# Layer 1's one-hots one step earlier, and all five one-hots of an entry on VectorE from two scalars each

## The chip, the cores and the metric

The kernel runs on one core of one Trainium2 chip. The metric is the device time of one launch in microseconds, as the median of several runs.

## The reference

The computation is a graph network of two stages on 12,500 nodes and 400,000 edges, which are sorted by `dst`. The first stage (called `L0_gnn` in the reference) holds two message passes, and the change concerns those two.

```python
w = relu(edge_attr @ w1 + b1) @ w2 + b2            # a matrix for every edge
msg_s = einsum('ei,eij->ej', x[dst], wa) * inv     # 16 numbers an edge
msg_v = einsum('ei,eij,ec->ejc', x[dst], wb, sh1)  # 12 numbers an edge
out = segment_sum(msg, src, N) / counts            # by src, which is random
...
msg = (path_a + path_b) * scale                    # second pass, from s0[dst], v0[dst]
node1 = segment_sum(msg, src, N) / counts
```

Both passes gather by `dst` and sum by `src`. The kernel calls them layer 0 and layer 1. Its layer 2 is the relational network that follows, with sums by `dst`; the change leaves it alone.

## The kernel before, in words

**Groups, turns and steps.** A pass goes over 625 groups of 640 edges (5 tiles of 128). Five groups make a turn, so there are 125 turns, and the place of a group in its turn is `u`. Each engine has a list of steps with lags (`pipelined`, L67): at its step s it works on group s minus lag, in the order of the list. Engines meet through semaphores alone, and each works its own list strictly in order.

**The messages.** ACT makes a selection matrix from the targets (`find_reads`, L1298 and L1302, tile `reads`). PE gathers the rows with it (`read_window`, L1224), ACT copies them out (`take_rows`, L1325). PE makes the edge matrices in two portions (`weights_first` with 2 tiles, `weights_second` with 3, both L1237), and VectorE (DVE in the profile) multiplies them by the rows (`multiply`, L1423, the portions have 640 and 960 elements) and sums up (`reduce`, L1440). Each message is then cut into three bf16 parts by turns: ACT `high` (L1332), DVE `without_high` (L1455), ACT `middle` (L1337), DVE `without_middle` (L1462), ACT `low` (L1342). POOL scatters the parts to a table in device memory, sorted into buckets of 256 nodes by `src` (`scatter`, L1192, 5 indirect DMAs a group).

**The entries.** Once enough groups lie in the table, the sums by `src` start, on the same engines: 28 turns (`OFFSET`) behind the messages, each turn takes 7 entries of 640 sorted edges. The list `TAKEN` gives them out to the five steps of a turn as 2, 1, 2, 1, 1. SP loads an entry (`load_sorted`, L1169, tile `got`). A one-hot of 128 edges by 256 nodes is needed for each of its 5 tiles (tile `which`), and they are made like this:

- ACT `relative` (L1361) adds the entry's offset (`entry_code`) to the five loaded codes, which gives the tile `code`.
- DVE `find_which` (L1489) makes four of the five one-hots: `span` (0 to 255, bf16) is compared with one column of `code`.
- ACT makes the fifth: `measure` (L1367, |span - code|, tile `far`) and `find_which` (L1374, relu(1 - far)).

PE multiplies them with the loaded parts (`sum_block`, L1282, 10 matmuls an entry), and DVE adds the result to `sums` (`add_block`, L1499; it reads its column from `entry_col` into a register first).

**The order of the work around the change.** The lags are these (28 turns are `after`):

```python
pipelined(pe, [(1, weights_first), (0, read_window), (1, weights_second), (OFFSET * U + 5, sum_block)])
pipelined(act, [(5, low), (4, high), (0, find_reads), (0, take_rows), (after + 3, relative), (4, address),
                (after + 3, measure), (4, middle), (after + 4, find_which)])
pipelined(dve, [(after + 6, add_block), (0, along_products), (3, without_middle), (0, along_sums), (1, reduce),
                (0, multiply_first), (after + 4, find_which), (2, without_high), (0, multiply_second)])
```

So in layer 1 the PE's `sum_block` takes the one-hots that DVE makes after `multiply_first` of the same round. A `sum_block` also waits until `add_block` has emptied its PSUM bank: in layer 0 for the entry step just before it (one bank), in layer 1 with its two banks for the last but one, except at u = 0, where it is the one just before (`free_since`). This wait shows in the profile as one on DVEq L1502.

A pass has three stretches: the first 28 turns have messages alone (**lean**), the next 97 have messages and entries (**dense**), and the last 28 have entries alone (**tail**).

Of the kernel before, what the change touches and what calls it, by code (L numbers as in the profile page):

```python
# [20 lines left out]
BF16 = mybir.dt.bfloat16  # L21
# [6 lines left out]
P = 128  # L28
# [3 lines left out]
G = 5  # L32
# [39 lines left out]
def need(eng, sem, value):  # L72

    if isinstance(value, int) and value <= 0:
        return
    eng.wait_ge(sem, value)
# [41 lines left out]
def build(nc, x, eaT, he, ev, indices, dst_cols, dst_first, meta, w1, b1, w2, bn0, bn1, ws, wa, basis, comp, out):  # L118
    ctx = ExitStack()
    with ctx:  # L120
        def sb(name, shape, dt=FP32, on=ctx):
            return on.enter_context(nc.sbuf_tensor(name, shape, dt))
# [12 lines left out]
        def sem(name, on=None):  # L135
            if on is None:
                return ctx.enter_context(nc.semaphore(name))
            if id(on) not in owned:
                owned[id(on)] = []
                on.callback(free_semaphores, on)  # L140
            owned[id(on)].append(nc.alloc_semaphore(name=name))
            return owned[id(on)][-1]
# [919 lines left out]
        def conv_pass(layer, semaphores, bucket_sems, sums):  # L1062
# [4 lines left out]
             ranked, rank_read, position_ready, _, in_ready, _, hidden_out, _, preset, hid_mm, hid_ready, w_done, mult_done,  # L1067
             _, msg_ready, _, _, dest_ready, _, _, turned, filled,
             reduced, _, measured, reads_ready, rows_mm, rows_taken, _, _, _) = semaphores
            sorted_in, code_ready, which_ready, far_ready, which_act, block_sums, block_added, entries_added = bucket_sems  # L1070
            gw = (NS, F0)[layer]
            ni, nj = ((NS, J), (J, NS))[layer]
            start = (NV, 0)[layer]
# [7 lines left out]
            ncols = 3 * nf + (layer == 0)  # L1081
            banks = ((0, 0, 0, 0, 0), (0, 1, 0, 1, 0))[layer]
            free_since = ((0, 0, 0, 0, 0), (0, 2, 1, 1, 1))[layer]
            on_dve, on_act = range(0, G - 1), G - 1
            dests = (3, 2)[layer]
            with ExitStack() as st:
                name = lambda s: f"{s}_{layer}w"
# [18 lines left out]
                way = sb(name("way"), [P, U, G, 3], on=st)  # L1106
                got = sb(name("got"), [P, V, G, width], on=st)
                got_parts = got[:].bitcast(BF16)
                code = sb(name("code"), [P, V, G], on=st)
                far = sb(name("far"), [P, V, SPAN], BF16, on=st)  # L1110
                which = sb(name("which"), [P, V, G, SPAN], BF16, on=st)
                if layer == 0:
                    feat = sb(name("feat"), [P, U, GE], on=st)
# [87 lines left out]
                def _(pe):  # L1201
# [69 lines left out]
                    def sum_block(turn, u):  # L1271
                        batch = turn * U + u
                        need(pe, block_added, batch - free_since[u])
                        for v in TAKEN[u]:
                            need(pe, sorted_in[v], 16 * (turn + 1))
                            need(pe, which_ready, turn * V + v + 1)
                            need(pe, which_act, turn * V + v + 1)
                            pe.sem_inc(passed)
                            for h in range(2):
                                at = ((v - TAKEN[u][0]) * 2 + h) * ncols  # L1280
                                for g in range(G):
                                    mm = nc.tensor.matmul(ps_block[:, banks[u], at:at + ncols], which[:, v, g, h * P:(h + 1) * P],  # L1282
                                                          got_parts[:, v, g, 0:ncols], start=g == 0, stop=g == G - 1)
                        mm.then_inc(block_sums, 1)
# [7 lines left out]
                def _(act):  # L1292
# [61 lines left out]
                        nc.scalar.activation(payload[:, u, :, width - 2], codes[:, bass.ds(n * G, G)],  # L1354
                                             ACT.Copy).then_inc(dest_ready, 1)

                    def relative(turn, u):
                        for v in TAKEN[u]:
                            need(act, sorted_in[v], 16 * (turn + 1))
                            need(act, which_ready, turn * V + v - V + 1)  # L1360
                            nc.scalar.activation(code[:, v, :], got[:, v, :, width - 2], ACT.Identity,  # L1361
                                                 bias=entry_code[:, bass.ds(turn * V + v, 1)]).then_inc(code_ready, 1)

                    def measure(turn, u):
                        for v in TAKEN[u]:
                            need(act, code_ready, turn * V + v + 1)
                            nc.scalar.activation(far[:, v, :], span[:], ACT.Abs, bias=code[:, v, on_act:on_act + 1],  # L1367
                                                 scale=-1.0).then_inc(far_ready, 1)

                    def find_which(turn, u):  # L1370
                        need(act, block_sums, turn * U + u - U + 1)
                        for v in TAKEN[u]:
                            need(act, far_ready, turn * V + v + 1)
                            nc.scalar.activation(which[:, v, on_act, :], far[:, v, :], ACT.Relu, bias=ones[:, 0:1],  # L1374
                                                 scale=-1.0).then_inc(which_act, 1)
                    need(act, preset, presets)
                    after = OFFSET * U
                    if layer == 0:
                        pipelined(act, [(6, low), (5, high), (0, find_reads), (1, relu_first), (1, take_rows), (after + 3, relative),
                                        (5, address), (after + 3, measure), (1, relu_second), (5, middle), (after + 4, find_which)])  # L1380
                    else:
                        pipelined(act, [(5, low), (4, high), (0, find_reads), (0, take_rows), (after + 3, relative), (4, address),
                                        (after + 3, measure), (4, middle), (after + 4, find_which)])

                @block.vector
                def _(dve):
# [97 lines left out]
                    def find_which(turn, u):  # L1484
                        need(dve, block_sums, turn * U + u - U + 1)
                        for v in TAKEN[u]:
                            need(dve, code_ready, turn * V + v + 1)
                            for g in on_dve:
                                ins = nc.vector.tensor_scalar(which[:, v, g, :], span[:], code[:, v, g:g + 1], None, ALU.is_equal)  # L1489
                            ins.then_inc(which_ready, 1)  # L1490

                    def add_block(turn, u):
# [11 lines left out]
                    if layer == 0:  # L1504
                        pipelined(dve, [(after + 6, add_block), (3, vectors), (1, multiply_first), (4, without_middle), (after + 4, find_which),
                                        (1, multiply_second), (0, find_member), (1, pick_rank), (3, without_high), (2, reduce), (1, place)])
                    else:
                        pipelined(dve, [(after + 6, add_block), (0, along_products), (3, without_middle), (0, along_sums), (1, reduce),
                                        (0, multiply_first), (after + 4, find_which), (2, without_high), (0, multiply_second)])
                    flat = sums[:].rearrange("p h b f -> p (h b) f")  # L1510
                    dve.wait_ge(entries_added, ENTRIES)
                    nc.vector.tensor_tensor(flat[:, :, nf:2 * nf], flat[:, :, 2 * nf:3 * nf], flat[:, :, nf:2 * nf], ALU.add).then_inc(entries_added, 1)
# [6 lines left out]

        def bucket_semaphores(layer, st):  # L1520
            return ([sem(f"sorted_in{v}_s{layer}", st) for v in range(V)],
                    *(sem(f"{what}_s{layer}", st) for what in ("code_ready", "which_ready", "far_ready", "which_act",
                                                               "block_sums", "block_added", "entries_added")))

        def node_semaphores(layer, st):
# [270 lines left out]
```

## Time and profile before

| | |
|---|---|
| runs | 14855.57 us median of 3 (14854.53 to 14862.04) |
| the profiled execution's own time | 14851.04 us |
| its span | 14849.2 us |
| busy | PE 10017.7, weight loads 5823.3, DVE 10943.5, ACT 7260.7, POOL 9027.3 us |
| mean granted TensorE clock | 0.841 |

The page divides the span into stretches by what each engine does: a setup of about 340 us, layer 0 up to about 5.1 ms, layer 1 up to about 10.8 ms, layer 2 for the rest. DVE is busy for nine tenths or more of nearly all slices of layer 0, for six tenths in layer 1. Busy time alone doesn't tell which engine limits a stretch; for that the waits are read, stretch by stretch.

### The profile page before, as it was taken

The page shows a single profiled execution, that of the slowest core. Times are in us where ns is not written, and L with a number is a line of the kernel's source. Part 1 is how long each engine was busy: PE and PEld are TensorE (multiplying, and loading weights), DVE is VectorE, ACT ScalarE, POOL GpSimd, SP SyncE. Part 2 cuts the span into 40 slices and gives each one's busy share as a digit, 9 for nine tenths or more (in the row PEclk, how much of TensorE's full clock was granted, in tenths as well). Part 3 has the DMA queues.
Part 4 walks back from the last instruction along what each step waited for, and adds up shares of the span by engine and source line. Part 5 has one row for each costly group of instructions (what it writes and reads, how often), then busy time and mean ns, then how long its engine had stood idle before and what let it go on. Part 6 is the DMA issues. An engine that isn't in the chain of part 4 may idle for free. (4 is left out here: it accounts for less than half of the span.)

```text
span 14849.2 us, 332398 instructions
## 1 busy us (share of the span) xinstructions
PE 10017.7 (67%) x70369; PEld 5823.3 (39%) x70370; DVE 10943.5 (74%) x24695; ACT 7260.7 (49%) x20881; POOL 9027.3 (61%) x9389
## 2 busy tenths in 40 slices
PE   3888777877775367655555555555357777777776
PEld 2545555555554244333333333333223333333332
DVE  7889999999997566666666666666667777777776
ACT  0656777777776444444444444444633333333332
POOL 0777666666663077655555555555157777777775
PEclk9999999999997588777777777777578888888887
DMA  1333333333332233222222222222122222222221
GB/s 73 90 87 101 103 103 103 103 102 103 103 103 76 58 64 61 58 52 52 52 52 52 52 53 52 53 52 52 38 41 40 40 40 40 40 40 40 40 40 31
DMA packets 1487782, 942.28 MB, mean 63 GB/s; under 512 B 780995, under 2 KB 1395115, under 8 KB 1486267
## 3 DMA queue, kind: packets, MB, share of 16 engines
q1 hardware_dynamic: 1187672, 796.44, 23.0%
q0 software_dynamic: 300000, 144.60, 5.5%
q8 instruction: 41, 0.67, 0.0%
q14 instruction: 69, 0.57, 0.0%
HBM read 729.67 MB, written 210.18 MB: 63 GB/s over the span
## 5 line engine op out<-in xcount | busy, mean ns | idle before, releaser
L1192 POOL DMA_INDIRECT sorted<-payload_1w,dest_1w x3125 | 3012.9, 964 | 2299.7 <-ACT payload_1w L1342 1475.5
L1192 POOL DMA_INDIRECT sorted<-payload_0w,dest_0w x3125 | 3034.5, 971 | 1301.4 <-issue 819.7
L761 POOL DMA_INDIRECT rows_2w<-x_tab,idx_2w x3125 | 2956.8, 946 | 1345.5 <-issue 952.5
L1237 PE MATMUL ps_w_1w<-w_sb,hid_1w 128*128 128x320 f32 x6250 | 2806.9, 596 | 215.9 <-DVE prod_1w L1423 195.9
L810 PE MATMUL ps_w_2w<-rel_parts,onehot_2w 128*128 128x272 bf16 x9375 | 1927.6, 323 | 990.9 <-DVE prod_2w L1005 934.3
L1237 PE MATMUL ps_w_0w<-w_sb,hid_0w 128*128 128x320 f32 x6250 | 2056.8, 461 | 339.3 <-DVE prod_0w L1423 271.6
L1237 PEld LDWEIGHTS ps_w_1w<-w_sb,hid_1w 128*128 128x128 f32 x6250 | 1483.5, 258 | 822.3 <-issue 392.2
L1282 PE MATMUL ps_block_1w<-got_1w,which_1w 128*128 128x48 bf16 x8750 | 419.4, 202 | 2017.4 <-DVE which_1w L1489 1354.6
L871 ACT ACTIVATE in_window_2w<-distance_2w,ones 128x640 f32<-128x640 f32 x625 | 517.3, 828 | 2314.7 <-PE ps_sum_2w L826 2314.5
L1005 DVE TENSOR_TENSOR prod_2w<-ps_w_2w,rows_2w 128x544 f32<-128x544 f32 x1250 | 1032.1, 861 | 605.0 <-DMA rows_2w<-x_tab,idx_2w 590.2
L1325 ACT ACTIVATE rows_1w<-ps_in_1w 128x160 f32<-128x160 f32 x625 | 189.7, 303 | 2627.0 <-PE ps_in_1w L1224 2558.4
L810 PEld LDWEIGHTS ps_w_2w<-rel_parts,onehot_2w 128*128 128x128 bf16 x9375 | 725.9, 105 | 1891.5 <-DVE prod_2w L1005 1064.5
L1462 DVE TENSOR_TENSOR low_rest_1w<-rest_1w,payload_1w 128x80 f32<-128x80 f32 x625 | 151.5, 242 | 1756.8 <-ACT payload_1w L1337 1751.2
L826 PE MATMUL ps_sum_2w<-in_window_2w,msg_2w 128*32 128x128 f32 x6250 | 1438.5, 318 | 5.1 <-DVE msg_2w L1041 5.1
L1237 PEld LDWEIGHTS ps_w_0w<-w_sb,hid_0w 128*128 128x128 f32 x6250 | 1106.8, 193 | 766.7 <-DVE prod_0w L1423 435.6
L1423 DVE TENSOR_TENSOR prod_0w<-ps_w_0w,rows_0w 128x640 f32<-128x640 f32 x1250 | 1230.8, 985 | 18.8 <-PE ps_w_0w L1237 18.7
L1282 PEld LDWEIGHTS ps_block_1w<-got_1w,which_1w 128*128 128x128 bf16 x8750 | 348.9, 108 | 2281.1 <-issue 2278.0
L1423 DVE TENSOR_TENSOR prod_1w<-ps_w_1w,rows_1w 128x640 f32<-128x640 f32 x1250 | 1226.3, 981 | 2.7 <-PE ps_w_1w L1237 2.7
L1440 DVE TENSOR_REDUCE msg_1w<-prod_1w 128x80 f32<-128x1600 f32 x625 | 1130.3, 1809 | 0.0
L1440 DVE TENSOR_REDUCE msg_0w<-prod_0w 128x100 f32<-128x1600 f32 x625 | 1130.0, 1808 | 0.0
L866 ACT ACTIVATE distance_2w<-places,from_first_2w 128x128 f32<-128x128 f32 x3125 | 981.2, 389 | 119.7 <-DVEq L924 30.0
L1208 PE MATMUL ps_in_0w<-feat_0w,w_sb 128*96 128x320 f32 x2500 | 910.1, 447 | 102.9 <-ACT rows_0w L1325 94.2
(301 smaller groups left out, 16666.7 us busy)
## 6 DMA issues: line engine op xcount, KB each, us to landing
got_0w<-sorted SPq DMA_DIRECT2D x875, 120.0 KB
targets_0w<-short SPq DMA_DIRECT2D x625, 160.0 KB
targets_1w<-short SPq DMA_DIRECT2D x625, 160.0 KB
types_2w<-short SPq DMA_DIRECT2D x625, 160.0 KB
feat_0w<-eaT SPq DMA_DIRECT2D x625, 120.0 KB
hidden<-hid_0w SPq DMA_DIRECT2D x625, 120.0 KB
hid_1w<-hidden SPq DMA_DIRECT2D x625, 120.0 KB
got_1w<-sorted SPq DMA_DIRECT2D x875, 65.0 KB, 1.8
```

Of the source, the lines that this page charges most:

```text
L761: nc.gpsimd.indirect_dma_start(out=rows[:, u, g, :], out_offset=None, in_=table, in_offset=bass.IndirectOffsetOnAxis(ap=idx[:, u, frm, g:g ...
L810: mm = nc.tensor.matmul(ps_w[:, g, 0:wcols], onehot[:, u, g * P:(g + 1) * P], rel_parts[:, k, :], start=k == 0, stop=k == 2)
L826: mm = nc.tensor.matmul(ps_sum[0:fw, u % 3, 0:P], msg[:, u, g, start:start + fw], in_window[:, u, g, :], start=g == 0, stop=g == G - 1)
L866: ins = nc.scalar.activation(distance[:, g * P:(g + 1) * P], places[:], ACT.Abs, bias=from_first[:, bass.ds(n * G + g, 1)], scale=-1.0)
L871: nc.scalar.activation(in_window[:, u].rearrange("p g r -> p (g r)"), distance[:], ACT.Relu, bias=ones[:, 0:1], scale=-1.0).then_inc(same_ ...
L1005: nc.vector.tensor_tensor(prod[:, RING[u], g0:g1, :].rearrange("p g (j i) -> p g j i", i=ni), ps_w[:, g0:g1, 0:wcols].rearrange("p g (j i) ...
L1192: nc.gpsimd.indirect_dma_start(out=table, out_offset=bass.IndirectOffsetOnAxis(ap=dest[:, u, g:g + 1], axis=0), in_=payload[:, u, g, :], i ...
L1208: nc.tensor.matmul(ps_in[0:DH, 0:GE // 2], w1_sb[:], feat[:, u, c * (GE // 2):(c + 1) * (GE // 2)], start=True, stop=True).then_inc(hid_mm, 1)
L1237: mm = nc.tensor.matmul(ps_w[:, g, 0:W], hid[:, u, g * P:(g + 1) * P], w2_sb[:, layer, :], start=True, stop=True)
L1282: mm = nc.tensor.matmul(ps_block[:, banks[u], at:at + ncols], which[:, v, g, h * P:(h + 1) * P], got_parts[:, v, g, 0:ncols], start=g == 0 ...
L1423: nc.vector.tensor_tensor(prod[:, RING[u], g0:g1, :].rearrange("p g (j i) -> p g j i", i=ni), ps_w[:, g0:g1, 0:W].rearrange("p g (j i) -> ...
L1440: nc.vector.reduce_sum(msg[:, u, :, 0:nj], prod[:, RING[u]].rearrange("p g (j i) -> p g j i", i=ni), AX.X).then_inc(msg_ready if layer == ...
```

## The change

In both layers ACT no longer takes part in the one-hots: `relative`, `measure` and ACT's `find_which` are gone, with the tiles `code` and `far` and three semaphores. DVE's `find_which` waits for the loaded entry itself and makes all five one-hots, each with one instruction: `span` minus the entry's offset (first scalar, one number a partition) is compared with the loaded code (second scalar, one number a partition). In layer 1 alone, the step has lag 3 in place of 4. In layer 0 the lag stays 4.

```diff
-            on_dve, on_act = range(0, G - 1), G - 1
...
-                code = sb(name("code"), [P, V, G], on=st)
-                far = sb(name("far"), [P, V, SPAN], BF16, on=st)
...
                             need(pe, which_ready, turn * V + v + 1)
-                            need(pe, which_act, turn * V + v + 1)
...
-                    def relative(turn, u):
-                        for v in TAKEN[u]:
-                            need(act, sorted_in[v], 16 * (turn + 1))
-                            need(act, which_ready, turn * V + v - V + 1)
-                            nc.scalar.activation(code[:, v, :], got[:, v, :, width - 2], ACT.Identity,
-                                                 bias=entry_code[:, bass.ds(turn * V + v, 1)]).then_inc(code_ready, 1)
...
                     if layer == 0:
-                        pipelined(act, [(6, low), (5, high), (0, find_reads), (1, relu_first), (1, take_rows), (after + 3, relative),
-                                        (5, address), (after + 3, measure), (1, relu_second), (5, middle), (after + 4, find_which)])
+                        pipelined(act, [(6, low), (5, high), (0, find_reads), (1, relu_first), (1, take_rows),
+                                        (5, address), (1, relu_second), (5, middle)])
                     else:
-                        pipelined(act, [(5, low), (4, high), (0, find_reads), (0, take_rows), (after + 3, relative), (4, address),
-                                        (after + 3, measure), (4, middle), (after + 4, find_which)])
+                        pipelined(act, [(5, low), (4, high), (0, find_reads), (0, take_rows), (4, address),
+                                        (4, middle)])
...
                         for v in TAKEN[u]:
-                            need(dve, code_ready, turn * V + v + 1)
-                            for g in on_dve:
-                                ins = nc.vector.tensor_scalar(which[:, v, g, :], span[:], code[:, v, g:g + 1], None, ALU.is_equal)
+                            need(dve, sorted_in[v], 16 * (turn + 1))
+                            for g in range(G):
+                                ins = nc.vector.tensor_scalar(which[:, v, g, :], span[:], entry_code[:, bass.ds(turn * V + v, 1)],
+                                                              got[:, v, g, width - 2:width - 1], ALU.subtract, ALU.is_equal)
                             ins.then_inc(which_ready, 1)
...
                     else:
                         pipelined(dve, [(after + 6, add_block), (0, along_products), (3, without_middle), (0, along_sums), (1, reduce),
-                                        (0, multiply_first), (after + 4, find_which), (2, without_high), (0, multiply_second)])
+                                        (0, multiply_first), (after + 3, find_which), (2, without_high), (0, multiply_second)])
```

PE's and SP's instructions and their order stay as they are. On DVE, at the start of the dense loop of layer 1 (the first row here is the product of `multiply_first`, the last that of `multiply_second`), there stood before:

```order
L1423 TENSOR_TENSOR prod_1w<-ps_w_1w,rows_1w 128x640
L76 ISA x2
L1489 TENSOR_SCALAR which_1w<-span,code_1w 128x256 x4
L76 REGISTER_ALU x2
L1455 TENSOR_TENSOR rest_1w<-msg_1w,payload_1w 128x80
L76 REGISTER_ALU
L1423 TENSOR_TENSOR prod_1w<-ps_w_1w,rows_1w 128x960
```

and there stands now:

```order
L1400 TENSOR_TENSOR prod_1w<-ps_w_1w,rows_1w 128x640
L76 ISA x2
L1466 ISA
L1466 TENSOR_SCALAR which_1w<-span,entry_code,got_1w 128x256 x5
L1466 ISA
L1466 TENSOR_SCALAR which_1w<-span,entry_code,got_1w 128x256 x5
L76 REGISTER_ALU x2
L1432 TENSOR_TENSOR rest_1w<-msg_1w,payload_1w 128x80
```

An entry has five one-hots in place of four, and at this place of the loop the step has two entries in place of one: it is the next step's work, a step earlier.

On ACT, in the same loop, from the copy of the gathered rows on, there stood before (a step with one entry; the copy of the middle parts, L1337, comes behind the last row):

```order
L1325 ACTIVATE rows_1w<-ps_in_1w 128x160
L76 REGISTER_ALU
L1361 ISA
L1361 ACTIVATE code_1w<-got_1w,entry_code 128x5
L1353 ISA
L1353 ACTIVATE dest_1w<-dest_all 128x5
L1354 ISA
L1354 ACTIVATE payload_1w<-codes 128x5
L76 REGISTER_ALU
L1367 ACTIVATE far_1w<-span,code_1w 128x256
```

and there stands now, down to the middle parts (L1333, which was L1337) and the next low parts:

```order
L1321 ACTIVATE rows_1w<-ps_in_1w 128x160
L1349 ISA
L1349 ACTIVATE dest_1w<-dest_all 128x5
L1350 ISA
L1350 ACTIVATE payload_1w<-codes 128x5
L1333 ACTIVATE payload_1w<-rest_1w 128x5x16
L1338 ACTIVATE payload_1w<-low_rest_1w 128x5x16
```

Nothing of the entries is left on ACT, and the middle parts follow the addresses at once.

## Rows read from the trace of the kernel before

**Rows 1.** Windows: layer 0 dense, layer 1 lean, layer 1 dense; busy by engine, PE clock.

```profile
1250.00:4630.00 3380.00, 2699.06 (x21851) 1799.78 (x21848) 3220.05 (x7664) 2453.36 (x7284) 2344.24 (x2411) 0.98 0.39 103
5300.00:6050.00 750.00, 524.02 (x2996) 305.76 (x2995) 504.52 (x835) 331.75 (x964) 568.96 (x594) 0.82 0.33 62
6060.00:10430.00 4370.00, 2577.91 (x18644) 1665.39 (x18643) 2692.33 (x6695) 1893.65 (x5836) 2321.18 (x2404) 0.77 0.25 52
```

**Rows 2.** Waits in 6100 to 10400 us (layer 1 dense): total us, times, longest.

```profile
DVE low_rest_1w L1462 <- ACT payload_1w L1337: 1516.3, 470, 5.2
...
PE ps_block_1w L1282 <- DVE which_1w L1489: 1181.2, 462, 4.2
...
PE ps_block_1w L1282 <- DVEq L1502: 561.6, 95, 6.6
```

**Rows 3.** Waits in 2000 to 4500 us (layer 0 dense), those of DVE.

```profile
DVE msg_0w L1447 <- DVE sums_0w L1499: 88.6, 354, 0.3
...
DVE low_rest_0w L1462 <- ACT payload_0w L1337: 9.0, 24, 0.4
```

**Rows 4.** Timeline of layer 1 dense: start us, us, engine, line; a step with u = 0.

```profile
8024.81 1.65 DVE L1489 TENSOR_SCALAR which_1w<-span,code_1w 128x256 bf16<-128x256 bf16 x8
...
8026.37 0.23 DVE L1455 TENSOR_TENSOR rest_1w<-msg_1w,payload_1w 128x80 f32<-128x80 f32 x1
8026.52 1.15 DVE L1423 TENSOR_TENSOR prod_1w<-ps_w_1w,rows_1w 128x960 f32<-128x960 f32 x1
...
8027.59 0.24 DVE L1499 TENSOR_TENSOR sums_1w<-ps_block_1w,sums_1w 128x96 f32 x1
8028.08 0.22 DVE L1406 TENSOR_TENSOR turn_prod_1w<-rows_1w,way_1w 128x60 f32<-128x60 f32 x1 [0.24 <-DVE sums_1w L1499]
8028.23 0.96 PE L1282 MATMUL ps_block_1w<-got_1w,which_1w 128*128 128x48 bf16 x20 [6.55 <-DVEq L1502]
...
8029.01 2.48 PE L1237 MATMUL ps_w_1w<-w_sb,hid_1w 128*128 128x320 f32 x4
8031.29 0.61 PE L1224 MATMUL ps_in_1w<-window_1w,reads_1w 128*128 128x32 bf16 x15
...
8032.21 0.30 ACT L1361 ACTIVATE code_1w<-got_1w,entry_code 128x5 f32<-128x5 f32 x1
...
8032.61 0.49 ACT L1367 ACTIVATE far_1w<-span,code_1w 128x256 bf16<-128x256 bf16 x1
8033.01 0.25 ACT L1337 ACTIVATE payload_1w<-rest_1w 128x80 bf16<-128x80 f32 x1
...
8033.39 0.24 DVE L1462 TENSOR_TENSOR low_rest_1w<-rest_1w,payload_1w 128x80 f32<-128x80 f32 x1 [5.09 <-ACT payload_1w L1337]
```

**Rows 5.** Timeline of layer 1 lean: the same chain from PE's `weights_first` on.

```profile
5706.23 1.34 PE L1237 MATMUL ps_w_1w<-w_sb,hid_1w 128*128 128x320 f32 x4 [0.43 <-DVE prod_1w L1423]
...
5708.83 0.24 DVE L1462 TENSOR_TENSOR low_rest_1w<-rest_1w,payload_1w 128x80 f32<-128x80 f32 x1 [1.31 <-issue]
```

**Rows 6.** One-hots of layers 0 and 1 on DVE: count, ns min/median/max, first and last start.

```profile
L1489 DVE TENSOR_SCALAR which_0w<-span,code_0w x3500: 266/279/517, 1245.1 to 5077.7; 128x256 bf16<-128x256 bf16 x195
...
L1489 DVE TENSOR_SCALAR which_1w<-span,code_1w x3500: 266/279/509, 6054.0 to 10783.8; 128x256 bf16<-128x256 bf16 x195
```

**Rows 7.** The scatters of layers 0 and 1 on POOL, same columns.

```profile
L1192 POOL DMA_INDIRECT sorted<-payload_0w,dest_0w x3125: 952/958/1187, 375.9 to 4663.8; - x196
L1192 POOL DMA_INDIRECT sorted<-payload_1w,dest_1w x3125: 952/958/1191, 5180.3 to 10461.6; - x196
```

**Rows 8.** Timeline of the setup: L363 has one scalar from memory, the others none.

```profile
4.51 0.21 DVE L347 TENSOR_SCALAR not_before<-diff_i 128x128 bf16<-128x128 int32 x1
...
24.09 0.55 DVE L363 TENSOR_SCALAR minus_node<-first,lane 128x625 f32<-128x625 int32 x1
24.55 1.78 DVE L364 TENSOR_SCALAR len<-work 128x3125 f32<-128x3125 f32 x1
```

**Rows 9.** A bf16 comparison with a constant, by line: count, busy us, mean ns.

```profile
L530 DVE TENSOR_SCALAR member<-bucket 128x3125 bf16<-128x3125 bf16 x49 | 47.3, 967 | 0.0
```

More of the change, by code:

```diff
@@ L1069, in conv_pass @@
              reduced, _, measured, reads_ready, rows_mm, rows_taken, _, _, _) = semaphores
-            sorted_in, code_ready, which_ready, far_ready, which_act, block_sums, block_added, entries_added = bucket_sems
+            sorted_in, which_ready, block_sums, block_added, entries_added = bucket_sems
             gw = (NS, F0)[layer]
@@ L1355, in address @@
                                              ACT.Copy).then_inc(dest_ready, 1)
-                    def relative(turn, u):
-                        for v in TAKEN[u]:
-                            need(act, sorted_in[v], 16 * (turn + 1))
-                            need(act, which_ready, turn * V + v - V + 1)
-                            nc.scalar.activation(code[:, v, :], got[:, v, :, width - 2], ACT.Identity,
-                                                 bias=entry_code[:, bass.ds(turn * V + v, 1)]).then_inc(code_ready, 1)
[L1364 to L1375, printed above, removed]
                     need(act, preset, presets)
@@ L1521, in bucket_semaphores @@
             return ([sem(f"sorted_in{v}_s{layer}", st) for v in range(V)],
-                    *(sem(f"{what}_s{layer}", st) for what in ("code_ready", "which_ready", "far_ready", "which_act",
+                    *(sem(f"{what}_s{layer}", st) for what in ("which_ready",
                                                                "block_sums", "block_added", "entries_added")))
```

## The prediction
> **What bounds the kernel now.** I read the windows first. Each row gives the length, then busy time of PE, weight loads, DVE, ACT and POOL, then the granted clock. In layer 0's dense stretch DVE is busy for 3220 of 3380 us [rows 1]. What is left is the pause behind `add_block`, 88.6 us of 2500; for ACT's parts DVE waits 9.0 us [rows 3]. So layer 0 is bound by VectorE. POOL ran 2411 scatters there, 482.2 groups, which gives 7.01 us a step and 35.05 us a turn.
>
> In layer 1's dense stretch 2404 scatters in 4370 us make 9.09 us a step and **45.45 us a turn**, although no engine is busy for more than 62% [rows 1]. The waits tell why [rows 2]. In 4300 us (94.6 turns) DVE waits 1516 us for ACT's middle parts, 16.0 us a turn; PE waits 1181 us for DVE's one-hots and 562 us (95 times, once a turn) for `add_block`. That is a ring: DVE multiplies and makes the one-hots; PE stands at `sum_block` until they are there, then makes the next weights and gathers the next rows; ACT, in order, copies those rows, works on the codes, and only then copies the middle parts that DVE stands for. DVE's own work is thus 45.45 - 16.0 = **29.45 us a turn**.
>
> The lean stretch is bound by POOL: 594 scatters in 750 us [rows 1], 6.31 us a step, 31.6 a turn. This is the floor of any turn with messages.
>
> **The change, part by part.**
>
> *The fifth one-hot on DVE.* Eight one-hots take from 8024.81 to 8026.37 [rows 4], 0.195 us each. Seven more a turn make 7 x 0.195 = 1.37 us. In layer 0, where nothing hides DVE, this costs 97 x 1.37 = **+133 us**. The Trainium skill, "VectorE: DVE Perf Modes", section on the TRN2 errata, has 58 cycles plus a quarter of the elements for such an instruction, by which I estimate 122 cycles or 127 ns and +86 us; the row is longer, and the sum goes by the row.
>
> *The second scalar from memory.* No row shows an instruction with two. One costs something: a comparison of 128 elements with a constant takes 0.21 us, 3125 fp32 elements take 1.78 [rows 8], so fp32 costs 0.524 ns an element on top of 0.143 us. With one scalar from memory 625 elements take 0.55 us [rows 8], where 0.47 would be expected. In bf16 the slope is (967 - 143) / 3125 = 0.264 ns [rows 9], so 256 elements would take 0.211 us; with one scalar they take 0.279 [rows 6]. One such scalar costs 0.07 us. For the second I take 0, since 0.07 us looks like one read's delay ahead of the stream, in which a second read can lie; the other end is 0.07 again. A gain is excluded, as nothing is taken from the instruction. L363 already has two operations and keeps its rate, so the second operation is free.
>
> *ACT's three instructions go.* In layer 0 they hide behind DVE: 0. In layer 1 `relative` and `measure` stand in the ring: 8032.21 to 8032.41 and 8032.61 to 8033.01 [rows 4], 0.6 us an entry.
>
> *Lag 3 in layer 1.* PE's `sum_block` now finds its one-hots made a step before. The 1181 us of rows 2 vanish, and PE starts the next weights as soon as `multiply_first` is done. From there to DVE's `without_middle` the ring takes 5708.83 - 5706.23 = 2.60 us with a quick PE [rows 5]. With a slow one it is 8033.39 - 8029.01 - 0.6 = 3.78 us [rows 4]: there four passes of weights take 2.28 us in place of 1.18, at the lower of TensorE's two clocks (1.2 for 2.4 GHz) after 6.55 us of idling; the mean granted clock of this stretch is 0.77, of the lean one 0.82 [rows 1]. In that time DVE has one-hots (0.98 for one entry, 1.95 for two), `without_high` 0.15, `multiply_second` 1.07, `add_block` 0.49 (some 0.9 for two) and 0.15 [rows 4], 2.8 to 4.2 us. So four of the five steps lose nothing at the quick clock, and together 1.6 us at the slow one.
>
> *What is late next.* At u = 0 PE waits for `add_block` of the step before, which DVE does at the beginning of the very step whose middle parts hang on that PE work. Chain [rows 4]: 8027.59 `add_block`, 8028.23 `sum_block`, 8029.01 weights, 8031.29 rows, 8033.39 `without_middle`: 5.80 us, less ACT's 0.6 = 5.2. DVE has 0.64 us of work in it (two steps of 0.49 and 0.15), so 4.56 us of waiting remain once a turn; 3.5 if the weights go at the quick clock.
>
> A turn of layer 1 is then 29.45 + 1.37 + 4.56 = 35.4, plus 0 to 1.6 in the other steps; I take **36.0** (34.3 to 37.0). The gain is 97 x (45.45 - 36.0) = **-917 us**.
>
> *DVE's wait for the loaded entry.* Queued behind it are `without_high` and `multiply_second`. SP issues the load in its step one later, but SP's step waits only for PE's work of five groups earlier, so I count 0. The lean stretches and layer 2 have no one-hots: 0.
>
> *Tails.* They last from the last scatter to the last one-hot: 414 us in layer 0, 322 in layer 1 [rows 6, 7]. Seven one-hots more a turn make at most 28 x 1.37 = +38 us each; ACT's hand-over and the lag give some back. I take +20 for both (-40 to +76).
>
> Sum: 133 - 917 + 20 = -764 us on the execution's 14851, so 14087; the median of the runs stands 5 us above it: **14,090 us**. With the bounds of the turn and the tails, and the second scalar free, 13,870 to 14,245.
>
> **The rivals.**
>
> *The second scalar costs a second 0.07 us.* Layer 0: 35 one-hots x 0.068 x 97 = +231. Layer 1 as much, less what the small waits cover, +190. Tails +67. Time **14,580**. For it: one scalar does cost that [rows 6, 8, 9]. Against it: reads can overlap. Chance 0.27.
>
> *Only ACT's share comes off the ring*, since PE is then held elsewhere. Turn 45.45 - 7 x 0.6 + 1.37 = 42.6, time **14,730**. Against it: PE's wait for the one-hots is named in 462 steps [rows 2]. Chance 0.07.
>
> *The wait at u = 0 isn't there*, and POOL's 31.6 us bounds the turn: -1343 + 153, time **13,665**. Against it: 95 waits on DVEq with a mean of 5.9 us [rows 2]. Chance 0.05.
>
> *POOL is slowed by VectorE's one-hots.* If the 35 one-hots of a turn held POOL for all of their 0.195 us, its turn would be 31.6 + 6.8 = 38.4 us, above DVE's 36.4 in layer 0 and above 36.0 in layer 1: +194 and +233 us, time **14,520**. Against it: a scatter takes 958 ns without one-hots (568.96 / 594), 972 and 966 with 28 a turn [rows 1]. The Trainium skill, "SBUF — State Buffer", under Terms, says that the two engines take turns at a shared pair of ports, the loser blocked for the whole instruction; by that rule it would go like this, and the trace shows 14 ns of it. Chance 0.04.
>
> *Slower than before: the new form loses the fast rate.* Place: the 35 one-hots of every turn, in both layers. At the product's rate, 960 elements in 1.07 us [rows 4], 256 elements take 0.29 us in place of 0.07 (256 x 0.264 ns), some 0.2 us more each. Layer 0: +679. Layer 1: 7.0 more a turn, less the small waits, so its gain falls by about 600. Tails about +270. Time **15,640**. It decides from about 94 ns on, since each ns costs 97 x 35 x 2 plus the tails, 8.2 us. Against it: L363 keeps its rate with two operations and one scalar from memory. Chance 0.04.
>
> **How the numbers follow.** The forecast has the rest, 0.53. The range of 8 in 10 takes in the forecast with its bounds, the second scalar and the shared port, and leaves out the others: 13,850 to 14,620. Some 0.2% (30 us) is what a measurement of this kernel can tell from no change. Faster: all but the last rival and a little of the turn's unknowns, 0.95; same 0.01; slower 0.04.
>
> **What would show it.** In the profile after, layer 0 dense has 36.4 us a turn, layer 1 dense near 36, and DVE stays the busiest. A one-hot takes 0.28 us (with the second scalar's price 0.35). PE's wait for `which_1w` is gone; DVE waits for `payload_1w` about once a turn, some 4.5 us; DVEq waits stay at one a turn; the granted clock of layer 1 rises over 0.77. The prediction is wrong if a one-hot takes over 0.3 us, if DVE waits for the loaded entries, or if layer 1's turn is outside 34.3 to 37.0 us.

## The result and the profile after

The changed kernel takes **14519.99 us**, the median of 4 runs (14519.56 to 14522.14), against 14855.05 us before (4 runs): ratio 0.9774, 95% interval 0.9757 to 0.9791. That is 335 us less, where the forecast had 765 less and 14,090 us. The first rival, with a price on the second scalar, gave 14,580. The profiled execution took 14522.14 us with a span of 14520.3.

The windows of after, for the same three stretches and with the same columns as [rows 1]:

```profile
1250.00:4980.00 3730.00, 2847.16 (x21819) 1892.24 (x21818) 3554.20 (x8325) 1792.99 (x5264) 2338.89 (x2407) 0.95 0.36 93
5700.00:6440.00 740.00, 518.83 (x2949) 303.01 (x2948) 498.58 (x825) 323.73 (x941) 561.62 (x586) 0.82 0.31 62
6460.00:10050.00 3590.00, 2312.20 (x18682) 1568.81 (x18679) 3014.54 (x7371) 1289.64 (x3831) 2353.43 (x2408) 0.84 0.34 64
```

The scatters count the turns, 25 to each. Layer 0 has 2407 in 3730 us, **38.74 us a turn** (35.05 before, 36.4 forecast). Layer 1 has 2408 in 3590 us, **37.27 us a turn** (45.45 before, 36.0 forecast). The lean stretch is what it was, 6.31 us a step. So both dense stretches miss the forecast in the same direction, by 2.3 and 1.3 us a turn. What they share is the 35 one-hots a turn.

The tiles of after (count, ns min/median/max, first and last start), against [rows 6, 7]:

```profile
L1466 DVE TENSOR_SCALAR which_0w<-span,entry_code,got_0w x4375: 327/342/564, 1241.8 to 5483.2; 128x256 bf16<-128x256 bf16 x199
...
L1466 DVE TENSOR_SCALAR which_1w<-span,entry_code,got_1w x4375: 327/341/556, 6452.5 to 10453.8; 128x256 bf16<-128x256 bf16 x199
```

```profile
L1189 POOL DMA_INDIRECT sorted<-payload_0w,dest_0w x3125: 952/958/1191, 374.0 to 5017.9; - x196
L1189 POOL DMA_INDIRECT sorted<-payload_1w,dest_1w x3125: 952/958/1166, 5586.1 to 10082.5; - x196
```

A one-hot has a median of **342 ns** where it had 279. The same rows give the bill by stretch: the main part runs from the first scatter to the last, the tail from there to the last one-hot.

| us | main, layer 0 | tail | main, layer 1 | tail |
|---|---|---|---|---|
| before | 4287.9 | 413.9 | 5281.3 | 322.2 |
| after | 4643.9 | 465.3 | 4496.4 | 371.3 |
| difference | +356 | +51 | -785 | +49 |
| forecast | +133 | +20 for both tails | -917 | |

The differences make -329, which is that of the profiled executions (14522.14 - 14851.04).

The waits of after in 6100 to 10000 us, layer 1 (total us, times, longest), against [rows 2]:

```profile
PE ps_w_1w L1234 <- DVE prod_1w L1400: 905.7, 674, 2.2
...
DVE low_rest_1w L1439 <- ACT payload_1w L1333: 515.5, 195, 4.5
PE ps_block_1w L1278 <- DVEq L1480: 422.2, 94, 4.5
```

PE's wait for `which_1w` (1181 us before) is gone from the rows. DVE's wait for the middle parts has fallen, but these 515.5 us are not all dense: the first one-hot of layer 1 starts at 6452.5, and 82.3 us of the wait fall in the lean stretch before it. In the window of the dense stretch alone, 6460 to 10050 us, it is

```profile
DVE low_rest_1w L1439 <- ACT payload_1w L1333: 437.4, 141, 4.5
```

which over 96.3 turns is **4.5 us a turn** (16.0 before). The wait for `add_block` has stayed: 94 times, 4.5 us each. PE now waits for VectorE's products instead, which is how it looks when VectorE is the engine that sets the pace. No row names a wait of DVE for a loaded entry.

The timeline of after in 8000 to 8042 us (start, us, engine), with the one-hots of two entries and a step with u = 0, against [rows 4]:

```profile
8004.69 2.65 DVE L1466 TENSOR_SCALAR which_1w<-span,entry_code,got_1w 128x256 bf16<-128x256 bf16 x10
...
8007.25 0.23 DVE L1432 TENSOR_TENSOR rest_1w<-msg_1w,payload_1w 128x80 f32<-128x80 f32 x1
...
8034.58 0.25 DVE L1477 TENSOR_TENSOR sums_1w<-ps_block_1w,sums_1w 128x96 f32 x1
...
8035.06 0.22 DVE L1383 TENSOR_TENSOR turn_prod_1w<-rows_1w,way_1w 128x60 f32<-128x60 f32 x1 [0.24 <-DVE sums_1w L1477]
...
8035.22 0.96 PE L1278 MATMUL ps_block_1w<-got_1w,which_1w 128*128 128x48 bf16 x20 [4.49 <-DVEq L1480]
...
8036.00 2.48 PE L1234 MATMUL ps_w_1w<-w_sb,hid_1w 128*128 128x320 f32 x4
8038.27 0.61 PE L1221 MATMUL ps_in_1w<-window_1w,reads_1w 128*128 128x32 bf16 x15
...
8039.39 0.26 ACT L1333 ACTIVATE payload_1w<-rest_1w 128x80 bf16<-128x80 f32 x1
8039.77 0.24 DVE L1439 TENSOR_TENSOR low_rest_1w<-rest_1w,payload_1w 128x80 f32<-128x80 f32 x1 [4.49 <-ACT payload_1w L1333]
```

Ten one-hots take 8007.25 - 8004.69 = 2.56 us, 0.256 each, where they took 0.195: **0.061 us more each**. The chain of u = 0 is the one that the forecast wrote down: from `add_block` at 8034.58 to `without_middle` at 8039.77 are 5.19 us (5.2 forecast), and DVE stands for 4.49 of them (4.56 forecast).

### The profile page after: what moved, and what is told of

Its sections match the earlier page's. It is cut to its first block and busy times, and to the rows that moved or that the text cites. A ratio compares the mean times of both kernels' runs of the same rounds, so it can differ in the third digit from the quotient of the medians.

```text
span 14520.3 us, 322656 instructions
## 1 busy us (share of the span) xinstructions
PE 9875.0 (68%) x70369; PEld 5814.2 (40%) x70370; DVE 11796.7 (81%) x26445; ACT 5538.3 (38%) x15631; POOL 9054.3 (62%) x9389
## 5 line engine op out<-in xcount | busy, mean ns | idle before, releaser
L1234 PE MATMUL ps_w_1w<-w_sb,hid_1w 128*128 128x320 f32 x6250 | 2544.4, 549 | 1049.1 <-DVE prod_1w L1400 1043.3
L1234 PE MATMUL ps_w_0w<-w_sb,hid_0w 128*128 128x320 f32 x6250 | 2137.0, 475 | 608.4 <-DVE prod_0w L1400 549.4
L1234 PEld LDWEIGHTS ps_w_1w<-w_sb,hid_1w 128*128 128x128 f32 x6250 | 1361.9, 236 | 1662.4 <-DVE prod_1w L1400 1190.9
L1466 DVE TENSOR_SCALAR which_1w<-span,entry_code,got_1w 128x256 bf16<-128x256 bf16 x4375 | 1180.6, 357 | 61.1 <-DVE sums_1w L1477 61.1
L1466 DVE TENSOR_SCALAR which_0w<-span,entry_code,got_0w 128x256 bf16<-128x256 bf16 x4375 | 1179.9, 352 | 60.3 <-DVE sums_0w L1477 57.9
L1308 ACT ACTIVATE hid_0w<-ps_in_0w,b_sb 96x320 f32<-96x320 f32 x1250 | 651.1, 521 | 1379.9 <-PE ps_in_0w L1205 1268.2
L1205 PE MATMUL ps_in_0w<-feat_0w,w_sb 128*96 128x320 f32 x2500 | 950.0, 464 | 105.5 <-ACT rows_0w L1321 98.0
L1022 DVE TENSOR_REDUCE msg_2w<-prod_2w 128x85 f32<-128x1360 f32 x625 | 974.5, 1559 | 0.0
```

Of the source, the lines that this page charges most:

```text
L1022: nc.vector.reduce_sum(msg[:, u, :, 0:nj], prod[:, RING[u]].rearrange("p g (j i) -> p g j i", i=ni), AX.X).then_inc(msg_ready if layer == ...
L1205: nc.tensor.matmul(ps_in[0:DH, 0:GE // 2], w1_sb[:], feat[:, u, c * (GE // 2):(c + 1) * (GE // 2)], start=True, stop=True).then_inc(hid_mm, 1)
L1234: mm = nc.tensor.matmul(ps_w[:, g, 0:W], hid[:, u, g * P:(g + 1) * P], w2_sb[:, layer, :], start=True, stop=True)
L1466: ins = nc.vector.tensor_scalar(which[:, v, g, :], span[:], entry_code[:, bass.ds(turn * V + v, 1)], got[:, v, g, width - 2:width - 1], AL ...
```

## The experiments

Theory A: the forecast's steps hold, and the miss is the second scalar from memory. Rivals: the second operation costs it, or the address of the offset that is held in a register, or where the scalars lie; and for layer 1, that something other than the one-hots takes the time. Each run below is one execution beside the kernel before on the same chip, unless it says otherwise. The kernel before took from 14848.83 to 14871.07 us on these chips, so a difference of some 20 us between runs on different chips is not told from the times alone; there the rows by stretch decide.

**Which part does what.** First the two parts of the change apart: the new one-hots with layer 1 still at lag 4, and lag 3 in the kernel before.

```diff
-                                        (0, multiply_first), (after + 3, find_which), (2, without_high), (0, multiply_second)])
+                                        (0, multiply_first), (after + 4, find_which), (2, without_high), (0, multiply_second)])
```

> The change with layer 1's one-hots left at lag 4: only the form of the one-hots changes. Theory A (the lag gives the gain, the form costs): layer 0 and the tails lose what they lost in the change (+358 and +100 us), and layer 1's dense turn keeps the ring through the one-hots: 45.45 us, less ACT's 0.6 us for each of 7 entries (4.2), plus DVE's longer one-hots (37.27 - 45.45 + 16.0 - 4.9 = about +2.9 more own work), so some 44 us; time 15,150 to 15,300 us. Rival B (ACT's three instructions were what held layer 1): the gain of layer 1 stays whatever the lag, 14,520 to 14,600 us.

Measured: 15200.11 us (before 14848.83), **351 us slower**. The waits of this kernel in 6500 to 9900 us:

```profile
PE ps_block_1w L1278 <- DVE which_1w L1466: 979.2, 383, 3.4
...
DVE low_rest_1w L1439 <- ACT payload_1w L1333: 869.0, 383, 4.5
```

Without the lag the ring stays: PE stands for the one-hots 383 times. Layer 1's main part is only 128 us shorter than before (5153.4 us), as ACT's share comes off the ring and longer one-hots come on.

```diff
-                                        (0, multiply_first), (after + 4, find_which), (2, without_high), (0, multiply_second)])
+                                        (0, multiply_first), (after + 3, find_which), (2, without_high), (0, multiply_second)])
```

(this one in the kernel before)

> The kernel before with lag 3 for DVE's find_which in layer 1 and nothing else: ACT still makes code, far and the fifth one-hot. Theory A: layer 0 and both tails as before; in layer 1 the wait for the one-hots is gone, the chain at u = 0 keeps ACT's 0.6 us (5.8 - 0.64 = 5.2 us), and the other steps lose 0 to 3 us a turn: 29.45 + 5.2 + 0 to 3 = 34.7 to 37.7 us a turn in place of 45.45, which gives 13,810 to 14,100 us. Rival B: ACT's share has to go too, the turn stays above 41 us and the time above 14,400 us.

Measured: 14029.15 us, **820 us faster**, the whole of it in layer 1 (main part 4467.7). Its window there:

```profile
6400.00:9300.00 2900.00, 1828.38 (x15188) 1237.13 (x15186) 2194.34 (x5444) 1548.19 (x4749) 1874.54 (x1946) 0.86 0.32 64
```

That is 2900 / (1946 / 25) = 37.26 us a turn, the same as after, although here ACT still makes its share ahead of `middle` and DVE only four one-hots. So the lag gives all of the change's gain. On top of it the new one-hots cost 14520 - 14029 = 491 us.

**What in the new one-hot costs.** Three kernels change one operand of the same instruction. Two leave the entry's offset out of the comparison, the other takes the first entry's offset for all; the number of one-hots is the same.

```diff
-                                ins = nc.vector.tensor_scalar(which[:, v, g, :], span[:], entry_code[:, bass.ds(turn * V + v, 1)],
+                                ins = nc.vector.tensor_scalar(which[:, v, g, :], span[:], 0.0,
```

> The change with the constant 0 in place of the entry's offset as first scalar (the offset is left out of the comparison): two operations, one scalar from memory, all else equal. Theory A (the second scalar from memory costs 0.06 us): a one-hot comes every 0.195 us as before the change, not 0.256; layer 0 dense falls by 35 x 0.061 = 2.1 us a turn (-207 us), layer 1 by 1.3 to 2.1 us a turn (-126 to -207), the tails by some 60; time 14,030 to 14,130 us. Rival C (the second operation costs it): 14,520 us and 0.256 us a one-hot.

Measured: 13970.49 us, **550 us less than after**, and some 60 less than the expectation's lower end. The tile of this kernel and a step of its timeline:

```profile
L1466 DVE TENSOR_SCALAR which_0w<-span,got_0w x4375: 266/279/503, 1242.6 to 5205.1; 128x256 bf16<-128x256 bf16 x199
```

```profile
8015.50 2.04 DVE L1466 TENSOR_SCALAR which_1w<-span,got_1w 128x256 bf16<-128x256 bf16 x10
...
8017.46 0.23 DVE L1432 TENSOR_TENSOR rest_1w<-msg_1w,payload_1w 128x80 f32<-128x80 f32 x1
```

The subtraction is still in the instruction (of the constant 0), and it is back at 279 ns and 0.196 us from one to the next. The second operation is free; the operand from memory is what costs. The Trainium skill, "VectorE: DVE Perf Modes", section "Mode 4×_2P — both tricks at once", has the first operation in every other slice of the pipeline and the second in those between. By that a second operation takes no time of its own, and the trace agrees: 279 ns with one [rows 6] and with two.

```diff
-                                ins = nc.vector.tensor_scalar(which[:, v, g, :], span[:], entry_code[:, bass.ds(turn * V + v, 1)],
+                                ins = nc.vector.tensor_scalar(which[:, v, g, :], span[:], entry_code[:, 0:1],
```

> The change with the first scalar read from a fixed column of entry_code in place of the one that a register gives (so every entry uses the first entry's offset): two operations, two scalars from memory, no address from a register. Theory A (any second scalar from memory costs 0.06 us): 14,520 us within 20, a one-hot every 0.256 us. Rival D (the address that comes from a register costs it): 14,030 to 14,130 us, a one-hot every 0.195 us.

Measured: 14491.76 us, 28 less than after, a little outside the expected 20. The tile:

```profile
L1466 DVE TENSOR_SCALAR which_0w<-span,entry_code,got_0w x4375: 327/341/564, 1244.7 to 5469.8; 128x256 bf16<-128x256 bf16 x199
```

This kernel and the one with the constant ran on the same chip and differ by a column at a fixed address against the constant: **521 us** for the second scalar alone. By stretches it is 231 us in layer 0, 227 in layer 1, 35 and 31 in the tails. The address held in a register adds some 30 us to that; by stretches they lie in layer 0 (12) and in layer 1's tail (20). In that tail a row names them, the pause between `add_block` and the next one-hots, first in after (10083 to 10453 us), then in this kernel (10070 to 10420 us):

```profile
DVE which_1w L1466 <- DVE sums_1w L1477: 59.8, 136, 0.8
```

```profile
DVE which_1w L1466 <- DVE sums_1w L1477: 41.6, 136, 0.4
```

So each of these pauses is 0.13 us longer with the address in a register. The last of the three takes both scalars from one column of `got`:

```diff
-                                ins = nc.vector.tensor_scalar(which[:, v, g, :], span[:], entry_code[:, bass.ds(turn * V + v, 1)],
+                                ins = nc.vector.tensor_scalar(which[:, v, g, :], span[:], got[:, v, g, width - 2:width - 1],
```

> The change with both scalars read from the same column of got (span - code compared with code; the offset is left out of the comparison), so that there are two reads of one address and none whose address a register gives. Theory A (each read from memory is paid for in turn, wherever it lies): 0.34 us each, one every 0.256 us, time as e5_static_offset, 14,490 us within 20. Rival (it is the second place in memory that costs): 0.28 us each, 13,970 us.

Measured: 14486.46 us (before 14855.11), and the tile:

```profile
L1466 DVE TENSOR_SCALAR which_0w<-span,got_0w x4375: 327/341/563, 1243.2 to 5466.3; 128x256 bf16<-128x256 bf16 x199
```

So it isn't where the second scalar lies, nor that it lies in another tile: the same number twice costs as much, 516 us against the kernel with the constant.

**The forecast's own case, with all the work done.** ACT keeps `relative` but makes it last in its list, behind `middle`; DVE makes all five one-hots from `code` with one scalar; lag 3 in layer 1.

```diff
-                                        (4, middle)])
+                                        (4, middle), (after + 3, relative)])
...
-                            need(dve, sorted_in[v], 16 * (turn + 1))
+                            need(dve, code_ready, turn * V + v + 1)
                             for g in range(G):
-                                ins = nc.vector.tensor_scalar(which[:, v, g, :], span[:], entry_code[:, bass.ds(turn * V + v, 1)],
-                                                              got[:, v, g, width - 2:width - 1], ALU.subtract, ALU.is_equal)
+                                ins = nc.vector.tensor_scalar(which[:, v, g, :], span[:], code[:, v, g:g + 1], None, ALU.is_equal)
```

> The change with ACT's relative kept (behind middle in both lists): DVE makes all five one-hots from code, with one scalar from memory and one operation; lag 3 in layer 1. Theory A: the price of the second scalar is gone, a one-hot comes every 0.195 us, and what is left is the forecast's own case: layer 0 +133 us against the kernel before, layer 1's dense turn near 36.0 us; as e3_one_scalar (13970 us) or a little over it, 13,950 to 14,100 us. Rival (moving all five to DVE costs more than their own durations, for instance through POOL): above 14,200 us.

Measured: **13979.17 us** (before 14855.11). Its windows, layer 0 and layer 1, and DVE's wait in the second:

```profile
1300.00:4500.00 3200.00, 2507.67 (x20008) 1666.92 (x20006) 3057.72 (x7632) 1762.98 (x5439) 2119.18 (x2205) 0.98 0.38 99
6400.00:9300.00 2900.00, 1894.28 (x16028) 1275.22 (x16028) 2416.41 (x6336) 1206.49 (x3867) 1992.29 (x2056) 0.87 0.35 68
```

```profile
DVE low_rest_1w L1446 <- ACT payload_1w L1334: 361.2, 87, 4.5
```

Layer 0 has 36.28 us a turn (36.4 forecast), layer 1 35.26 (36.0 forecast). In layer 1 the 2900 us are 82.2 turns, so DVE waits 4.39 us a turn, and 35.26 - 4.39 = 30.87 is its own work, where the forecast had 29.45 + 1.37 = 30.82. The 87 waits in 82 turns say that the wait at u = 0 is nearly the only one: the 0.6 us that the forecast laid on top for the other steps doesn't exist. By stretches, against before: +116 in layer 0, -1003 in layer 1, +14 in the tails. Against this kernel, after has **+240 in layer 0, +218 in layer 1 and +86 in the tails: 544 us for the second scalar and its address** (541 by the medians), of which the fixed-address kernel puts some 520 down to the scalar. In layer 0 that is 2.46 us a turn: 35 x 0.061 = 2.14, 0.13 for the address held in a register, and 0.2 that no row names.

**The wait at u = 0.** It comes from the two banks of PSUM: with five entry steps to a turn they can't alternate over the turn's end. In layer 1 the entries are now given to four of the five steps, so that each `sum_block` waits for the last `add_block` but one.

```diff
-            banks = ((0, 0, 0, 0, 0), (0, 1, 0, 1, 0))[layer]
-            free_since = ((0, 0, 0, 0, 0), (0, 2, 1, 1, 1))[layer]
+            banks = ((0, 0, 0, 0, 0), (0, 1, 0, 1))[layer]
+            taken = (TAKEN, ((0, 1), (2,), (3, 4), (5, 6), ()))[layer]
+            steps = (U, U - 1)[layer]
+            free_since = (0, 1)[layer]
...
-                        batch = turn * U + u
-                        need(pe, block_added, batch - free_since[u])
-                        for v in TAKEN[u]:
+                        if not taken[u]:
+                            return
+                        need(pe, block_added, turn * steps + u - free_since)
+                        for v in taken[u]:
```

(the counts of the other functions go the same way)

> The change, with layer 1's seven entries of a turn given out as 2, 1, 2, 2, 0, so that its two PSUM banks alternate over the turns as well and no sum_block waits for the add_block just before it. Theory A (the once-a-turn wait at u = 0, 4.9 us of 37.27 in the profile after, is this bank's): DVE's wait for the middle parts falls under 1 us a turn, the dense turn of layer 1 to 32.5 to 33.5 us, POOL's floor being 31.6; time 14,050 to 14,150 us. Rival (the wait is PE's own lateness and shows up elsewhere): the turn stays above 35.5 us, time above 14,350 us.

Measured: 14211.36 us (before 14871.07, median of 7), 309 less than after, some 60 over the expectation's upper end. Its window and wait in layer 1:

```profile
6400.00:9300.00 2900.00, 2054.90 (x16486) 1378.24 (x16486) 2669.17 (x6482) 1158.91 (x3410) 2079.64 (x2143) 0.80 0.36 70
```

```profile
DVE low_rest_1w L1443 <- ACT payload_1w L1337: 89.6, 174, 1.7
```

The turn falls to 33.83 us. Of the 4.5 us of waiting about 1 a turn is left, in small pieces (174, at most 1.7 us). PE's wait for `add_block`, once a turn before, is in no row of this window. The edit also moves an entry from the fifth step to the fourth; that this row is gone shows that the bank is what gave way. The same edit on the kernel with the lag alone:

> Only the lag of the change (as e2_lag_alone, 14029 us), with the entries on four of five steps as in e6. e2's dense turn was 37.2 us, 7.0 of it DVE's wait for the middle parts. Theory A: 4.5 to 5 of these go, POOL's 31.6 becomes the floor; turn 32 to 33, time 13,520 to 13,620 us. Rival: as for e6, above 13,850 us.

Measured: 13696.59 us, 33.96 us a turn in layer 1, nearly 80 over the expectation's upper end. DVE's wait in 6400 to 9000 us tells why:

```profile
DVE low_rest_1w L1468 <- ACT payload_1w L1341: 330.4, 236, 2.8
```

The 2600 us are 76.6 turns, which share these 330.4 us, 4.3 each. ACT's `relative` and `measure` still stand ahead of the `middle` that DVE waits for. Taking them behind it is one line:

```diff
-                        pipelined(act, [(5, low), (4, high), (0, find_reads), (0, take_rows), (after + 3, relative), (4, address),
-                                        (after + 3, measure), (4, middle), (after + 4, find_which)])
+                        pipelined(act, [(5, low), (4, high), (0, find_reads), (0, take_rows), (4, address),
+                                        (4, middle), (after + 3, relative), (after + 3, measure), (after + 4, find_which)])
```

> e7 with ACT's relative and measure of layer 1 behind middle in its list, so that they are out of the ring. Theory A: what DVE still waits for the middle parts goes (0.6 us an entry), the turn comes down to POOL's 31.6 to 32.0; 30 to 100 us less than e7. Rival (POOL bounds e7 already): the same as e7 within 15 us.

Measured: 13492.91 us, **204 less**, twice what was expected at most. Window and wait, 6400 to 9000 us:

```profile
6400.00:9000.00 2600.00, 1921.86 (x15933) 1250.12 (x15929) 2298.44 (x5717) 1661.19 (x4978) 1978.21 (x2041) 0.85 0.39 75
```

```profile
DVE low_rest_1w L1468 <- ACT payload_1w L1341: 137.3, 233, 1.7
...
POOL sorted L1195 <- issue: 613.1, 2012, 0.3
```

The turn is 2600 / (2041 / 25) = 31.85 us, next to POOL's 31.6 of the lean stretch. POOL's scatters and the pauses in which it waits for nothing named fill 1978 + 613 = 2591 of the 2600 us; its wait for ACT's parts, 195 us in the kernel before this edit, is gone. Layer 1 has come to the floor of its scatters, with the fifth one-hot still on ACT.

**The opposite of the change, in layer 0.** There VectorE is the bound, so it gets less: ACT makes two of the five one-hots, VectorE three.

```diff
-            on_dve, on_act = range(0, G - 1), G - 1
+            on_dve, on_act = (range(0, G - 2), range(0, G - 1))[layer], (range(G - 2, G), range(G - 1, G))[layer]
...
-                            nc.scalar.activation(which[:, v, on_act, :], far[:, v, :], ACT.Relu, bias=ones[:, 0:1],
-                                                 scale=-1.0).then_inc(which_act, 1)
+                            for k, g in enumerate(on_act):
+                                ins = nc.scalar.activation(which[:, v, g, :], far[:, v % 4, k, :], ACT.Relu, bias=ones[:, 0:1], scale=-1.0)
+                            ins.then_inc(which_act, 1)
```

> e8 with two of the five one-hots of layer 0 on ACT and three on DVE. By the same arithmetic that priced the fifth one-hot on DVE: DVE's turn in layer 0 loses 7 x 0.195 = 1.37 us (35.05 to 33.7), ACT's gains 7 x 0.8 = 5.6 (25.4 to 31.0 busy); 97 x 1.37 = 133 us less than e8, 0 to 30 more from the tail. Rival (ACT, in order, becomes late with the middle parts and DVE waits): the same or slower than e8.

Measured, with 4 runs: **13346.48 us** (13345.10 to 13347.58) against 14871.07, ratio 0.8974 (0.8959 to 0.8989). That is 146 us less than the last kernel, where 133 to 163 were expected. Layer 0's window:

```profile
1300.00:4500.00 3200.00, 2619.29 (x21570) 1749.86 (x21568) 3053.88 (x6918) 2917.59 (x8526) 2286.14 (x2381) 1.00 0.41 107
```

That is 33.60 us a turn in layer 0, with ACT busy for 2918 of 3200 us. It beats both kernels, after by 1174 us.

## Why the prediction was wrong, step by step

- **The second scalar from memory: the step that failed.** The forecast took 0 between its ends of 0 and 0.07 us, because the first scalar's 0.07 looked like a read's delay in which a second could lie. The runs have 0.061 us for it, nearly the upper end, whatever its address: 279 to 342 ns a one-hot, 0.195 to 0.256 us from one to the next. That is 521 us in all, and 544 with the address held in a register. The rival that named it priced it at 488: 231 in layer 0, 190 in layer 1, 67 in the tails, against 231, 227 and 65 for the scalar alone. Layer 1 hides none of it; its waits are nearly all in one step, which would explain that.
- **The fifth one-hot**: +133 forecast, +116 measured with one scalar. Right.
- **The second operation is free.** Right; the kernel with the constant has two operations at 279 ns.
- **ACT's share and the lag take the one-hots' wait away.** Right: PE's wait for `which_1w` is gone, and the lag alone does it. What ACT's share is worth shows only behind the lag: without its pieces in the ring the turn goes from 37.26 to 35.26, in spite of the fifth one-hot.
- **The wait at u = 0 stays**: chain 5.2 forecast, 5.19 measured. Right. With four entry steps to a turn PE's wait for `add_block` is gone and DVE's falls to about 1 us a turn, so the bank is its cause.
- **Layer 1's turn**: 36.0 forecast, 35.26 with one scalar, since the 0.6 us of small waits didn't occur. The gain there is 1003 us with one scalar, where the forecast had 917; these 86 us are most of why the forecast's own case lies at 13,979 and not at 14,090. The miss of 430 us is thus 541 for the scalar and its address, less the 111 by which the rest came out lower than forecast. The rival's 14,580 comes as near as it does partly by luck: its price is some 55 too low, and the case to which it is added 111 too high.
- **DVE's wait for the loaded entry**: 0 forecast, and no such row.
- **Tails**: +20 forecast, +100 measured, of which 86 are the second scalar; with one scalar +14.

The rival of the shared port gave 14,520, which is the time measured to the microsecond, and it is refuted all the same. A scatter takes 2338.89 / 2407 = 972 ns in layer 0 and 2353.43 / 2408 = 977 in layer 1, against 972 and 966 before and 958 without one-hots, and POOL was busy for 63 and 66% of the dense stretches, so it doesn't bound the turn. The Trainium skill, "SBUF — State Buffer", under Terms, has the loser at the shared ports blocked for the other's whole instruction; by that rule 35 one-hots of 0.256 us, if each met a scatter, would lay an estimated 9.0 us on POOL's turn, and the trace shows 19 ns a scatter at most (977 against 958), 0.5 us a turn. A time that fits says little; the row of the mechanism decides.

The prediction's own list named two signs that came: a one-hot over 0.3 us (0.342) and a turn of layer 1 outside 34.3 to 37.0 us (37.27). The error was in choosing: both ends of an unknown price were written down, 35 instructions a turn in two layers hung on it, and the end that rested on a guess about overlap became the forecast. The one price worked out from rows, 0.07 us for the first scalar, was nearer.

## What to carry to other kernels

Count the operands that an instruction takes from memory, not only its elements: on this short fast instruction each scalar costs about as much as the data (an estimated 0.07 for the first and 0.061 us measured for the second, against 256 x 0.264 ns = 0.07), and it is paid at every use. An instruction taken from an engine with room and given to the one that bounds the stretch costs its full price; here it was enough to move that engine's work behind what the other waits for. And look for the same name in the waits after each edit: removing one wait of the ring (one-hots, then the bank, then ACT's pieces) showed the next each time, until POOL's floor.

## What was not expected of the hardware

- A second scalar from memory costs VectorE 0.061 us, also when it is the same column as the first, whose own cost is an estimated 0.07 (from the slopes of [rows 8, 9]; no run here has a one-hot without a scalar). The price is the operand's.
- An operand whose address is in a register costs some 30 us in all over one with a fixed address, not seen in the duration of the one-hot (342 and 341 ns) but in the pause before it: in layer 1's tail 0.13 us a time (59.8 against 41.6 us in 136). It isn't paid everywhere: layer 0's tail (465.3 and 464.4 us) and layer 1's main part (4496.4 and 4497.1) are as long with either.
- The granted clock of layer 1's dense stretch is 0.84 in after, but 0.77 to 0.78 in the two kernels with a fixed address or one column for both scalars, which are 28 and 34 us faster. Their turns there are as long (3540 us with 2373 scatters, 37.29), so the time doesn't hang on it; why the clock differs stays open.
